# Layer 0's last tile repacked: 44 of its 78 pairs in free rows, 34 three times in one tile

## The chip, the cores and the metric

The kernel runs on one core of one Trainium2 chip. The metric is device time in microseconds (us) from the first to the last instruction with what lies around it. The runs shown of the kernel before took 635.42 us (median of three, 635.05 to 636.41).

## The reference

A recommendation tower for 512 samples: 39 embedding fields of 16 numbers, three layers of a compressed interaction network (CIN), and a small dense network on top.

```python
e = jnp.stack([tbl_0[ids[:, 0]], ..., tbl_38[ids[:, 38]]], axis=1)      # 512 x 39 x 16
def _cin(x, Ws, bs):
    h = x
    for i, (W, b) in enumerate(zip(Ws, bs)):                            # L = 128 in each layer
        z = jnp.einsum('bfd,bgd->bfgd', x, h)
        cur = relu(jnp.einsum('bfgd,fgl->bld', z, W.reshape(F0, Fk, L)) + b[None, :, None])
        ...                                                             # half of cur is the next h, the rest is output
h = jnp.concatenate([z, dense_ctx], axis=1)
y = relu(relu(h @ W_top1 + b_top1) @ W_top2 + b_top2) @ W_top3
```

In layer 0 both factors are the embeddings, so the product of fields f and g comes twice. The kernel adds the two weights and forms each of the 39 x 40 / 2 = 780 pairs once.

## The kernel before, in words

The 512 samples are cut into 16 chunks of 32 (`CB`), so that a chunk has 32 x 16 = 512 columns (`CN`). A chunk's embeddings are gathered by POOL (L463), written to a buffer in HBM with fields as rows (`xT`, 59 rows of 512 columns a chunk, with some repeated at the end) and loaded again, in two arrangements.

*Layer 0.* The pair of field f and field f+k, for offsets k = 0 to 19, is a row. Three offsets (`J0`) of 39 fields make a tile of 117 rows (`R0`), and 20 offsets make 7 tiles (`T0`); the last holds offsets 18 and 19, so 78 pairs, and 39 rows with zero weight. `xa` holds row f three times, `xb` tile by tile rows f + 3t + j. Their product (`product0`, L265) is `z0`. For TensorE it is split: ScalarE rounds it to fp32r (hi, `split0`, L891), POOL subtracts (lo, `rest0`, L273), and TensorE does three passes a tile (`layer0`, L738): w_lo x hi, w_hi x hi and w_hi x lo, 21 passes of 128 x 512 for a chunk. The weights' two parts lie in `w0_sb`. The first two chunks go in plain fp32 (`float_layer0`, L720).

*Layers 1 and 2.* Here h (64 rows, held twice) is multiplied by rows of x that are repeated over partitions (`xrep`), in five groups of four tiles, g = 0 to 4. Half of the tiles go in fp32 (`zf`, L560, TensorE L777), half are split in three passes like layer 0 (`zs` or `zb`, `hl` and `hlb`, L588, L484, TensorE L753).

*The order.* Each engine has a written order, in pairs of chunks; engines meet at semaphores. TensorE does layer 1 of chunk c, layer 0 of c+1, layer 2 of c. VectorE does the products of layer 1 of c, then (`next_products`, L265) the first two products of layer 0 of chunk c+2, for which it waits for `x0_loaded`, then those of layer 2. POOL does the other two products and all rests of layer 0, and the gathers.

*SyncE's queue* issues all plain loads, one after the other. In a steady chunk: the load of `xa` and seven of `xb` (`load_x0`, L354, L356) for chunk c+2, once the products of c+1 are done; the eight early `xrep` loads (groups 0 and 1, double buffered); the store of gathered rows into `xT` (`store_x`, L307), once they have been gathered; the 13 late `xrep` loads (groups 2 to 4, L378), each group once layer 2 is done with its slot (`zs_made` for group 2). Eleven of the 13 have 128 rows, cut as 16 source rows by 8 copies; the last two have 64 rows, 8 by 8. An `xa` or `xb` load has 117 rows, cut as 39 by 3:

```python
def x0_shifted(c, t):
    return bass.AP(tensor=xT, offset=rows_at(c, J0 * t), ap=[[CN, F], [CN, J0], [1, CN]])
```

Of the kernel before, what the change touches and what calls it, by code (L numbers as in the profile page):

```python
# [23 lines left out]
F32 = mybir.dt.float32  # L24
F32R = mybir.dt.float32r
# [5 lines left out]
P = 128  # L31
F = 39
# [33 lines left out]
TOP = 512  # L66
TOP2 = 256
DENSE = 16


def build(nc, table, ids, bases, picks, w0a, w0b, w1s, w1f, w2s, w2f, biases, denseT, wt1, bt1, wt2, bt2, wt3, out):
    ctx = ExitStack()
    with ctx:
        def sb(name, shape, dt=F32):
            return ctx.enter_context(nc.sbuf_tensor(name, shape, dt))
# [17 lines left out]
        xa = sb("xa", [R0, CN])  # L93
        xb = sb("xb", [R0, T0, CN])
# [4 lines left out]
        z0 = sb("z0", [R0, 2, H, CN])  # L99
        hl0 = sb("hl0", [R0, T0, 2, CN], F32R)  # L100
        w0f_sb = sb("w0f_sb", [R0, T0, L])
        zb = sb("zb", [P, H, CN])
        hlb = sb("hlb", [P, 2, H, CN], F32R)
        w0_sb = sb("w0_sb", [R0, 2, T0, L], F32R)
# [20 lines left out]
        w0_in1 = z0[:, 1].rearrange("p h n -> p (h n)")[:, 0:T0 * L]  # L125

        z_first = [z0[:, 0], z0[:, 1], zb[0:R0], zf[0:R0, 0]]

        z_second = [z0[:, 0], z0[:, 1], results[0:R0, 1:1 + H], results[0:R0, 1 + H:2 + H]]
# [125 lines left out]
        def xrep_slot(q, g):  # L255
            return q * DOUBLE + g if g < DOUBLE else g + DOUBLE

        def tiles0(k):
            return min(H, T0 - H * k)

        def product0(eng, k, dst):

            n = tiles0(k)
            made = z0_made if k else z00_made
            eng.tensor_tensor(dst[:, 0:n, :], xb[:, H * k:H * k + n, :],  # L265
                              xa[:].unsqueeze(1).to_broadcast([R0, n, CN]), ALU.mult).then_inc(made, 1)

        def rest0(eng, c, k):

            n = tiles0(k)  # L270

            eng.wait_ge(hi0_made, (c - 2) * K0 + (k + 1))
            eng.tensor_tensor(hl0[:, H * k:H * k + n, 1, :], z0[:, k % 2, 0:n, :],  # L273
                              hl0[:, H * k:H * k + n, 0, :].bitcast(F32),
                              ALU.subtract).then_inc(lo0_made, 1)

        @block.sync
        def _(sp):
# [61 lines left out]

            def load_first_x0():

                sp.dma_start(xa[:], x0_rows(0)).then_inc(xa_first, 16)

                sp.sem_inc(x0_loaded, (1 + T0) * 16)
# [12 lines left out]
            def load_xrep(i, q, groups):  # L358

# [80 lines left out]
        def _(pool):  # L440
# [27 lines left out]
            def product(c, k):  # L468
                if k < 2:

                    pool.wait_ge(x0_loaded, (c + 1) * ((1 + T0) * 16))
# [83 lines left out]
        def _(dve):  # L555
# [79 lines left out]
                dve.tensor_tensor(w[1], src, w[0].bitcast(F32), ALU.subtract).then_inc(w_step, 1)  # L635

            dve.wait_ge(w_step, 4)
            for w in (w1_sb, w2_sb):
                dve.tensor_copy(w[HALF:P, 0, NG1 - 1, H - 1, :],
                                w[HALF:P, 1, NG1 - 1, H - 1, :].bitcast(F32)).then_inc(w_step, 1)  # L640

            dve.wait_ge(xa_first, 16)
            for t in range(T0):

                if t < 2 * H and t % H:
                    continue
# [3 lines left out]
                tt = dve.tensor_tensor(z_first[t // H][:, t % H:t % H + n, :], src,  # L650
                                       xa[:].unsqueeze(1).to_broadcast([R0, n, CN]), ALU.mult)
# [6 lines left out]
            def pair(i, first, last):  # L658
                for q in range(2):
                    c = i * 2 + q  # L660

                    def next_products():

                        dve.wait_ge(lo0_made, c * K0)
                        dve.wait_ge(x0_loaded, (c + 3) * ((1 + T0) * 16))
                        product0(dve, 0, z0[:, 0])
                        product0(dve, 1, z0[:, 1])

                    def third_products():
# [36 lines left out]
        def _(pe):  # L706
# [6 lines left out]
            def float_layer0(c, z, bank):  # L713

                for k in range(K0):

                    pe.wait_ge(*((z0_made, c * (K0 - 1) + k) if k else (z00_made, c + 1)))
                    for u in range(tiles0(k)):
                        t = H * k + u
                        mm = pe.matmul(bank[:], w0f_sb[:, t, :], z[k][:, u, :],  # L720
                                       start=(t == 0), stop=(t == T0 - 1))
                    mm.then_inc(hl0_free, 1)

            def layer0(c, bank_read):
# [148 lines left out]
        def _(act):  # L873
# [19 lines left out]
            def split12(layer, c, g):  # L893

# [190 lines left out]
```

## Time and profile before

| | |
|---|---|
| median of three runs | 635.42 us |
| the profiled execution's own time | 636.44 us |
| its span, first to last instruction | 634.6 us |
| instructions | 7697 |
| TensorE (PE), busy | 607.1 us, 96% |
| VectorE (DVE) | 561.0 us, 88% |
| POOL | 445.7 us, 70% |
| ScalarE (ACT) | 296.7 us, 47% |
| moved by the DMA engines | 123.15 MB, 194 GB/s over the span |
| hardware queue q1 | 76.2% of 16 engines' span |
| passes of layer 0 (L738) | 294, 69.5 us busy |
| products of layer 0 on VectorE waiting for `xb` | 4.1 us in six waits |

Busy shares are shares of the span; idle time of an engine that nothing waits for costs nothing. A matmul's span overlaps its neighbours', so the pace of passes is read from start to start. "SPq" is SyncE issuing DMAs. The DMA share is the mean over the 16 DMA engines. Line numbers are those of the kernel before.

### The profile page before, as it was taken

To read this page: it belongs to the slowest core of one execution; us is meant where nothing else is said; L and a number is where in the kernel's file an instruction comes from. 1 tells how busy PE (TensorE), PEld (TensorE's weight loads), DVE (VectorE), ACT (ScalarE), POOL (GpSimd) and SP (SyncE) were. 2 spreads that over 40 slices of the span, in tenths; PEclk is the share of its full clock that TensorE was granted. 3 is DMA by queue.
4 is the path that set the end of the run, shared out by engine and by line. 5 is a ranking of instruction groups with operands and counts; after the bars stand their busy time and mean duration, and the time that the engine had idled before them with its cause. 6 is when DMAs were issued, how large, how long until landed. Compare 5 with 4: busy or idle time off the path is not lost.

```text
span 634.6 us, 7697 instructions
## 1 busy us (share of the span) xinstructions
PE 607.1 (96%) x1956; PEld 367.8 (58%) x1956; DVE 561.0 (88%) x511; ACT 296.7 (47%) x343; POOL 445.7 (70%) x310
## 2 busy tenths in 40 slices
PE   4489899999999999999999999999999999999998
PEld 1135446566666666566666656666666656566553
DVE  0459897999999999999999999999999999989882
ACT  2223454545364454545374554546463544534333
POOL 5768684878888796978888787978888763802120
PEclk9989999999999999999999999999999999999999
DMA  7699979896979697896979697887979795947500
GB/s 237 145 227 245 239 196 245 199 233 160 248 160 241 159 248 207 205 251 158 238 169 251 155 257 179 222 235 169 241 163 248 165 249 152 225 107 194 136 1 0
DMA packets 100937, 123.15 MB, mean 194 GB/s; under 512 B 41453, under 2 KB 44514, under 8 KB 100666
## 3 DMA queue, kind: packets, MB, share of 16 engines
q1 hardware_dynamic: 95802, 121.69, 76.2%
q0 software_dynamic: 5120, 1.29, 1.8%
q8 instruction: 6, 0.10, 0.1%
q14 instruction: 9, 0.07, 0.0%
HBM read 119.95 MB, written 2.98 MB: 194 GB/s over the span
## 4 chain that ended last, share of the span: by engine, by line
PE 79%; POOL 9%; issue 3%; DVE 3%; DMA 3%; SPq 1%; ACT 1%; POOLq 0%; ACTq 0%; DVEq 0%
PE acc L777 37%; PE acc L753 30%; PE acc L738 10%; POOL emb L463 5%; DMA emb<-table,rows_first 1%; POOL hlb L484 1%; DMA xT<-emb 1%; DVE zf L560 1%; PE zs L861 1%; DMA xb<-xT 1%; POOL z L265 1%; POOL hl L273 1%; SPq L356 1%; DVE zs L560 1%; DVE z L265 1%
## 5 line engine op out<-in xcount | busy, mean ns | idle before, releaser
L753 PE MATMUL acc<-hl,w_sb 128*128 128x512 f32 x640 | 235.2, 489 | 1.4 <-ACT hl L909 0.8
L560 DVE TENSOR_TENSOR zf<-xrep,h 128x1024 f32<-128x1024 f32 x160 | 193.7, 1211 | 19.1 <-ACT h L879 18.8
L909 ACT CAST hl<-zs 128x1024 fp32r<-128x1024 f32 x112 | 113.6, 1014 | 178.4 <-DVE zs L560 143.0
L753 PEld LDWEIGHTS acc<-hl,w_sb 128*128 128x128 f32 x640 | 120.4, 189 | 96.0 <-issue 60.6
L484 POOL TENSOR_TENSOR hlb<-zb,hlb 128x1024 fp32r<-128x1024 f32 x48 | 114.1, 2377 | 80.7 <-ACT hlb L902 80.3
L463 POOL DMA_INDIRECT emb<-table,rows_sb x130 | 131.2, 1009 | 39.2 <-issue 34.7
L777 PE MATMUL acc<-zf,w1f_sb 128*128 128x512 f32 x320 | 151.3, 595 | 3.2 <-DVE zf L560 3.2
L777 PE MATMUL acc<-zf,w2f_sb 128*128 128x512 f32 x320 | 151.0, 594 | 2.3 <-DVE zf L560 2.3
L273 POOL TENSOR_TENSOR hl<-z,hl 117x1024 fp32r<-117x1024 f32 (+1 forms) x56 | 118.6, 2119 | 37.5 <-ACT hl L891 37.5
L588 DVE TENSOR_TENSOR hl<-zs,hl 128x1024 fp32r<-128x1024 f32 x112 | 136.3, 1217 | 8.0 <-ACT hl L909 7.3
L560 DVE TENSOR_TENSOR zs<-xrep,h 128x1024 f32<-128x1024 f32 x112 | 136.7, 1221 | 0.0
L777 PEld LDWEIGHTS acc<-zf,w1f_sb 128*128 128x128 f32 x320 | 60.4, 189 | 49.7 <-issue 42.1
L777 PEld LDWEIGHTS acc<-zf,w2f_sb 128*128 128x128 f32 x320 | 59.8, 189 | 50.4 <-issue 39.2
L879 ACT ACTIVATE h<-acc,bias_sb 64x512 f32<-64x512 f32 x64 | 41.6, 650 | 80.7 <-PE acc L753 59.6
L753 PE MATMUL acc<-hlb,w_sb 128*128 128x512 f32 x288 | 73.9, 392 | 1.1 <-POOL hlb L484 1.1
L902 ACT CAST hlb<-zb 128x1024 fp32r<-128x1024 f32 x48 | 50.4, 1050 | 49.0 <-DVE zb L560 31.5
L738 PE MATMUL acc<-hl,w_sb 117*128 117x512 f32 x294 | 69.5, 391 | 0.0
L738 PEld LDWEIGHTS acc<-hl,w_sb 117*128 117x128 f32 x294 | 55.2, 188 | 12.2
L753 PEld LDWEIGHTS acc<-hlb,w_sb 128*128 128x128 f32 x288 | 54.0, 188 | 13.9 <-POOL hlb L484 1.6
L560 DVE TENSOR_TENSOR zb<-xrep,h 128x1024 f32<-128x1024 f32 x48 | 58.2, 1212 | 3.5 <-POOL hlb L484 3.5
L891 ACT CAST hl<-z 117x1024 fp32r<-117x1024 f32 (+1 forms) x56 | 52.7, 940 | 2.1 <-DVE z L265 1.1
L265 POOL TENSOR_TENSOR z<-xb,xa 117x1024 f32<-117x1024 f32 (+1 forms) x28 | 51.5, 1840 | 0.1
(54 smaller groups left out, 213.1 us busy)
## 6 DMA issues: line engine op xcount, KB each, us to landing
xrep<-xT SPq DMA_DIRECT2D x304, 256.0 KB, 5.4
xb<-xT SPq DMA_DIRECT2D x105, 234.0 KB
xrep<-xT SPq DMA_DIRECT2D x32, 128.0 KB
xa<-xT SPq DMA_DIRECT2D x16, 234.0 KB
emb<-table,rows_sb POOLq DMA_INDIRECT x130
xT<-emb SPq DMA_DIRECT2D x16, 72.0 KB, 2.3
pre_dram<-xrep SPq DMA_DIRECT2D x1, 1024.0 KB, 7.9
xrep<-pre_dram SPq DMA_DIRECT2D x1, 1024.0 KB, 9.3
```

The lines of the kernel that those rows point to most:

```text
L265: eng.tensor_tensor(dst[:, 0:n, :], xb[:, H * k:H * k + n, :], xa[:].unsqueeze(1).to_broadcast([R0, n, CN]), ALU.mult).then_inc(made, 1)
L273: eng.tensor_tensor(hl0[:, H * k:H * k + n, 1, :], z0[:, k % 2, 0:n, :], hl0[:, H * k:H * k + n, 0, :].bitcast(F32), ALU.subtract).then_in ...
L463: pool.indirect_dma_start(out=emb[0:n, q, g, :], out_offset=None, in_=table, in_offset=bass.IndirectOffsetOnAxis(ap=rows[0:n, g:g + 1], ax ...
L484: pool.tensor_tensor(hlb[:, 1], zb[:], hlb[:, 0].bitcast(F32), ALU.subtract).then_inc(lob_made, 1)
L560: dve.tensor_tensor(dst, in0, h_of[layer][:].unsqueeze(1).to_broadcast([P, H, CN]), ALU.mult).then_inc(made, 1)
L588: dve.tensor_tensor(hl[:, n % HL_RING, 1], zs[:, n % 2], hl[:, n % HL_RING, 0].bitcast(F32), ALU.subtract).then_inc(lo_made, 1)
L738: mm = pe.matmul(bank[:], w0_sb[:, part_w, t, :], hl0[:, t, part_z, :], start=(t == 0 and part_w == 1), stop=(t == T0 - 1 and part_z == 1))
L753: mm = pe.matmul(bank[:], w[:, part_w, g, u, :], parts[:, part_z, u, :], start=False, stop=(stop and u == H - 1))
L777: mm = pe.matmul(bank[:], wf[:, g, u, :], zf[:, slot, u, :], start=(g == 0 and u == 0), stop=False)
L891: act.copy(hl0[:, H * k:H * k + n, 0, :], z0[:, k % 2, 0:n, :]).then_inc(hi0_made, 1)
L902: act.copy(hlb[:, 0], zb[:]).then_inc(hib_made, 1)
L909: act.copy(hl[:, made[0] % HL_RING, 0], zs[:, made[0] % 2]).then_inc(hi_made, 1)
```

## The change

Layer 0's 128 partitions have 11 rows free beside the 117 (`STAR` = 11). For the split chunks (from the third on), 44 of the last tile's 78 pairs, those of fields 0 to 10 with the fields 18 to 21 places on, go into these free rows of tiles 0 to 3 (`STAR_TILES` = 4). The other 34 pairs, of fields 11 to 20, fill 10 rows (`LAST_A`) by 4, with zero weights where a pair doesn't exist, and these 40 rows stand three times in the last tile: 120 rows (`LAST_ROWS`). The first copy's value is replaced by lo and gets w_hi, the second is hi with w_hi, the third hi with w_lo. So one pass gives the tile's three terms; layer 0 has 19 passes in place of 21. The other three edits follow from this: the loads, `hl0` with one slot for the last tile, and the weights' layout (`w0_sb` is built from a tile more, w_lo of the third copy being added into the last tile).

```diff
@@ load_x0
-                sp.dma_start(xa[:], x0_rows(c)).then_inc(x0_loaded, 16)
-                for t in range(T0):
-                    sp.dma_start(xb[:, t, :], x0_shifted(c, t)).then_inc(x0_loaded, 16)
+                sp.dma_start(xa[0:R0, :], x0_rows(c)).then_inc(x0_loaded, 16)
+                if known(c, 1):
+                    for t in range(T0):
+                        sp.dma_start(xb[0:R0, t, :], x0_shifted(c, t)).then_inc(x0_loaded, 16)
+                    return
+
+                star = bass.AP(tensor=xT, offset=rows_at(c, 0), ap=[[CN, STAR], [1, CN]])
+                sp.dma_start(xa[R0:P, :], star).then_inc(x0_loaded, 16)
+                for t in range(T0 - 1):
+                    sp.dma_start(xb[0:R0, t, :], x0_shifted(c, t)).then_inc(x0_loaded, 16)
+                star = bass.AP(tensor=xT, offset=rows_at(c, J0 * (T0 - 1)),
+                               ap=[[CN, STAR], [CN, STAR_TILES], [1, CN]])
+                sp.dma_start(xb[R0:P, 0:STAR_TILES, :], star).then_inc(x0_loaded, 16)
+
+                src = bass.AP(tensor=xT, offset=rows_at(c, STAR),
+                              ap=[[0, COPIES * STAR_TILES], [CN, LAST_A], [1, CN]])
+                sp.dma_start(xa_last[:], src).then_inc(x0_loaded, 16)
+                src = bass.AP(tensor=xT, offset=rows_at(c, STAR + J0 * (T0 - 1)),
+                              ap=[[CN, STAR_TILES], [CN, LAST_A], [1, CN]])
+                for p0 in range(0, LAST_ROWS, LAST_PAIRS):
+                    sp.dma_start(xb[p0:p0 + LAST_PAIRS, T0 - 1, :], src).then_inc(x0_loaded, 16)
@@ product0
-            eng.tensor_tensor(dst[:, 0:n, :], xb[:, H * k:H * k + n, :],
-                              xa[:].unsqueeze(1).to_broadcast([R0, n, CN]), ALU.mult).then_inc(made, 1)
+            rows = R0 if known(c, 1) else rows0(k)
+            a = xa_last if k == K0 - 1 and not known(c, 1) else xa
+            eng.tensor_tensor(dst[0:rows, 0:n, :], xb[0:rows, H * k:H * k + n, :],
+                              a[0:rows, :].unsqueeze(1).to_broadcast([rows, n, CN]), ALU.mult).then_inc(made, 1)
@@ rest0
+            rows = slice(0, LAST_PAIRS)
+            eng.tensor_tensor(hi0(k)[rows], z0[rows, k % 2, 0:1, :], hi0(k)[rows].bitcast(F32),
                               ALU.subtract).then_inc(lo0_made, 1)
@@ vector, once
+            dve.tensor_tensor(w0_sb[:, 0, T0 - 1, :], w0_sb[:, 0, T0 - 1, :].bitcast(F32), w0_sb[:, 1, T0, :].bitcast(F32),
+                              ALU.add).then_inc(w_step, 1)
@@ tensor, layer0
                     pe.wait_ge(hi0_made, (c - 2) * K0 + (k + 1))
+                    if k == K0 - 1:
+
+                        pe.wait_ge(lo0_made, (c - 2) * K0 + (k + 1))
+                        pe.matmul(bank[:], w0_sb[0:LAST_ROWS, 0, T0 - 1, :], hl0[0:LAST_ROWS, T0 - 1, :], start=False,
+                                  stop=True).then_inc(hl0_free, 1)
+                        continue
@@ scalar, split0
-                act.copy(hl0[:, H * k:H * k + n, 0, :], z0[:, k % 2, 0:n, :]).then_inc(hi0_made, 1)
+                rows = rows0(k)
+                act.copy(hi0(k)[0:rows], z0[0:rows, k % 2, 0:n, :]).then_inc(hi0_made, 1)
```

On SyncE, where the rows of a chunk are loaded ahead of the early `xrep` loads and the store of x, this stands before:

```order
L354 DMA xa<-xT 117x1x512
L356 DMA xb<-xT 117x1x512 x7
L378 DMA xrep<-xT 128x1x512 x8
L307 DMA xT<-emb 128x9x16
L307 DMA xT<-emb 96x16
```

and this after the change:

```order
L384 DMA xa<-xT 117x1x512
L391 DMA xa<-xT 11x512
L393 DMA xb<-xT 117x1x512 x6
L396 DMA xb<-xT 11x2048
L400 DMA xa_last<-xT 120x1x512
L404 DMA xb<-xT 40x1x512 x3
L426 DMA xrep<-xT 128x1x512 x8
L337 DMA xT<-emb 128x9x16
L337 DMA xT<-emb 96x16
```

Eight loads have become 13, and what was queued behind them stands in the same order behind them. On TensorE, in the steady loop, the end of layer 1, layer 0 of the next chunk and the start of layer 2 (`ISA` and `REGISTER_ALU` rows only prepare waits) before:

```order
L753 MATMUL acc1<-hl,w1_sb 128x512 x7
L731 ISA
L738 MATMUL acc0<-hl0,w0_sb 128x512 x6
L731 REGISTER_ALU
L738 MATMUL acc0<-hl0,w0_sb 128x512 x6
L731 REGISTER_ALU
L738 MATMUL acc0<-hl0,w0_sb 128x512 x6
L731 REGISTER_ALU
L738 MATMUL acc0<-hl0,w0_sb 128x512 x3
L747 REGISTER_ALU
L774 REGISTER_ALU
L777 MATMUL acc1<-zf,w2f_sb 128x512 x2
```

and after the change:

```order
L808 MATMUL acc1<-hl,w1_sb 128x512 x7
L781 ISA
L794 MATMUL acc0<-hl0,w0_sb 128x512 x6
L781 REGISTER_ALU
L794 MATMUL acc0<-hl0,w0_sb 128x512 x6
L781 REGISTER_ALU
L794 MATMUL acc0<-hl0,w0_sb 128x512 x6
L781 REGISTER_ALU
L785 MATMUL acc0<-hl0,w0_sb 128x512
L802 REGISTER_ALU
L829 REGISTER_ALU
L832 MATMUL acc1<-zf,w2f_sb 128x512 x2
```

The last three passes have become one, on a line of its own.

## Rows read from the trace of the kernel before

**Rows 1.** The page: busy time of TensorE, and the DMA engines in 40 slices

```profile
PE 607.1 (96%) x1956; PEld 367.8 (58%) x1956; DVE 561.0 (88%) x511; ACT 296.7 (47%) x343; POOL 445.7 (70%) x310
...
DMA  7699979896979697896979697887979795947500
```

**Rows 2.** VectorE's timeline: start us, us, what [idle before <-releaser]

```profile
105.15 1.23 DVE L265 TENSOR_TENSOR z<-xb,xa 117x1024 f32<-117x1024 f32 x1 [0.87 <-DMA xb<-xT]
...
138.48 2.36 DVE L265 TENSOR_TENSOR z<-xb,xa 117x1024 f32<-117x1024 f32 x2
...
210.11 2.36 DVE L265 TENSOR_TENSOR z<-xb,xa 117x1024 f32<-117x1024 f32 x2 [1.16 <-DMA xb<-xT]
...
315.70 2.36 DVE L265 TENSOR_TENSOR z<-xb,xa 117x1024 f32<-117x1024 f32 x2 [0.17 <-DMA xb<-xT]
...
318.40 1.22 DVE L560 TENSOR_TENSOR zf<-xrep,h 128x1024 f32<-128x1024 f32 x1 [0.33 <-ACT h L879]
...
386.21 2.35 DVE L265 TENSOR_TENSOR z<-xb,xa 117x1024 f32<-117x1024 f32 x2
...
492.67 1.22 DVE L265 TENSOR_TENSOR z<-xb,xa 117x1024 f32<-117x1024 f32 x1 [0.27 <-DMA xb<-xT]
...
527.89 1.22 DVE L265 TENSOR_TENSOR z<-xb,xa 117x1024 f32<-117x1024 f32 x1
```

**Rows 3.** Waits of the run: us in total, times, longest us

```profile
DVE w_sb L635 <- ACT w_sb L955: 10.3, 1, 10.3
...
PE acc L777 <- DVE zf L560: 5.4, 6, 2.8
...
DVE z L265 <- DMA xb<-xT: 4.1, 6, 1.2
```

**Rows 4.** SyncE's timeline (SPq: its DMA issues), the steady part

```profile
184.95 10.01 SPq L378 DMA_DIRECT2D xrep<-xT  x13
...
291.08 9.68 SPq L378 DMA_DIRECT2D xrep<-xT  x13
...
302.09 7.00 SPq L356 DMA_DIRECT2D xb<-xT  x7
...
309.29 5.58 SPq L378 DMA_DIRECT2D xrep<-xT  x8
...
324.65 1.63 SPq L307 DMA_DIRECT2D xT<-emb  x3
...
326.59 9.72 SPq L378 DMA_DIRECT2D xrep<-xT  x13
...
392.63 1.63 SPq L307 DMA_DIRECT2D xT<-emb  x3
```

**Rows 5.** Windows: us, busy of PE, PEld, DVE, ACT, POOL, PEclk, DMA share, GB/s

```profile
293.00:301.00 8.00, 8.00 (x29) 5.23 (x28) 7.36 (x8) 4.27 (x6) 7.53 (x5) 1.00 1.02 255
...
307.00:309.00 2.00, 2.00 (x8) 1.24 (x7) 2.00 (x3) 1.34 (x3) 1.84 (x2) 1.00 0.80 236
...
561.20:561.80 0.60, 0.60 (x3) 0.24 (x2) 0.60 (x1) 0.00 (x0) 0.00 (x0) 1.00 0.53 150
...
561.80:562.40 0.60, 0.60 (x4) 0.33 (x2) 0.60 (x2) 0.00 (x0) 0.00 (x0) 1.00 0.46 140
```

**Rows 6.** TensorE's timeline, end of layer 2 and layer 0

```profile
299.85 1.55 PE L753 MATMUL acc<-hlb,w_sb 128*128 128x512 f32 x6
...
301.24 1.02 PE L777 MATMUL acc<-zf,w1f_sb 128*128 128x512 f32 x2
...
316.53 4.97 PE L738 MATMUL acc<-hl,w_sb 117*128 117x512 f32 x21
...
321.33 1.02 PE L777 MATMUL acc<-zf,w2f_sb 128*128 128x512 f32 x2
```

**Rows 7.** POOL's timeline, the rest of the last tile

```profile
302.37 1.28 POOL L273 TENSOR_TENSOR hl<-z,hl 117x512 fp32r<-117x512 f32 x1 [0.20 <-ACT hl L891]
```

**Rows 8.** Windows as in rows 5, TensorE's granted clock

```profile
43.00:46.40 3.40, 3.40 (x7) 1.89 (x6) 3.40 (x4) 1.96 (x2) 0.62 (x1) 0.50 1.04 234
```

More of the change, by code:

```diff
@@ L68 @@
 DENSE = 16
+STAR = P - R0
+STAR_TILES = 4
+LAST_A = 10
+LAST_PAIRS = LAST_A * STAR_TILES
+COPIES = 3
+LAST_ROWS = COPIES * LAST_PAIRS
+X0_FIRST = 1 + T0
+X0_DMAS = 2 + (T0 - 1) + 1 + 1 + COPIES
 def build(nc, table, ids, bases, picks, w0a, w0b, w1s, w1f, w2s, w2f, biases, denseT, wt1, bt1, wt2, bt2, wt3, out):
@@ L92, in build @@
         emb = sb("emb", [P, 2, NG, D])
-        xa = sb("xa", [R0, CN])
-        xb = sb("xb", [R0, T0, CN])
+        xa = sb("xa", [P, CN])
+        xb = sb("xb", [P, T0, CN])
+        xa_last = sb("xa_last", [LAST_ROWS, CN])
         xrep = sb("xrep", [P, NG1 + DOUBLE, G, CN])
@@ L98, in build @@
         hl = sb("hl", [P, HL_RING, 2, H, CN], F32R)
-        z0 = sb("z0", [R0, 2, H, CN])
-        hl0 = sb("hl0", [R0, T0, 2, CN], F32R)
-        w0f_sb = sb("w0f_sb", [R0, T0, L])
+        z0 = sb("z0", [P, 2, H, CN])
+        hl0 = sb("hl0", [P, 2 * T0 - 1, CN], F32R)
+        w0f_sb = sb("w0f_sb", [P, T0 + 2, L])
         zb = sb("zb", [P, H, CN])
         hlb = sb("hlb", [P, 2, H, CN], F32R)
-        w0_sb = sb("w0_sb", [R0, 2, T0, L], F32R)
+        w0_sb = sb("w0_sb", [P, 2, T0 + 1, L], F32R)
         w1_sb = sb("w1_sb", [P, 2, NG1, H, L], F32R)
@@ L124, in build @@
         w0f = w0f_sb[:].rearrange("p t l -> p (t l)")
[L125 to L129 removed]
+        w0_in1 = xb[:].rearrange("p t n -> p (t n)")[:, 0:(T0 + 2) * L]
+        z_first = [z0[0:R0, 0], z0[0:R0, 1], zb[0:R0], zf[0:R0, 0]]
+        z_second = [z0[0:R0, 0], z0[0:R0, 1], results[0:R0, 1:1 + H], results[0:R0, 1 + H:2 + H]]
         pick_sb = direct2[0:R0, 0:PICKS]
@@ L256, in xrep_slot, with rows0, hi0, lo0 @@
             return q * DOUBLE + g if g < DOUBLE else g + DOUBLE
+        def rows0(k):
+            return LAST_ROWS if k == K0 - 1 else P if H * k < STAR_TILES else R0
+        def hi0(k):
+            return hl0[:, H * k:H * k + tiles0(k), :]
+        def lo0(k):
+            return hl0[:, T0 + H * k:T0 + H * (k + 1), :]
+        def x0_count(c):
+            return ((c + 1) * X0_FIRST if known(c, 0, 1) else (c - 1) * X0_DMAS + 2 * X0_FIRST) * 16
         def tiles0(k):
             return min(H, T0 - H * k)
-        def product0(eng, k, dst):
+        def product0(eng, c, k, dst):
             n = tiles0(k)
+            rows = R0 if known(c, 1) else rows0(k)
+            a = xa_last if k == K0 - 1 and not known(c, 1) else xa
             made = z0_made if k else z00_made
-            eng.tensor_tensor(dst[:, 0:n, :], xb[:, H * k:H * k + n, :],
-                              xa[:].unsqueeze(1).to_broadcast([R0, n, CN]), ALU.mult).then_inc(made, 1)
+            eng.tensor_tensor(dst[0:rows, 0:n, :], xb[0:rows, H * k:H * k + n, :],
+                              a[0:rows, :].unsqueeze(1).to_broadcast([rows, n, CN]), ALU.mult).then_inc(made, 1)
         def rest0(eng, c, k):
@@ L272, in rest0 @@
             eng.wait_ge(hi0_made, (c - 2) * K0 + (k + 1))
-            eng.tensor_tensor(hl0[:, H * k:H * k + n, 1, :], z0[:, k % 2, 0:n, :],
-                              hl0[:, H * k:H * k + n, 0, :].bitcast(F32),
+            if k < K0 - 1:
+                rows = rows0(k)
+                eng.tensor_tensor(lo0(k)[0:rows], z0[0:rows, k % 2, 0:n, :], hi0(k)[0:rows].bitcast(F32),
+                                  ALU.subtract).then_inc(lo0_made, 1)
+                return
+            rows = slice(0, LAST_PAIRS)
+            eng.tensor_tensor(hi0(k)[rows], z0[rows, k % 2, 0:1, :], hi0(k)[rows].bitcast(F32),
                               ALU.subtract).then_inc(lo0_made, 1)
@@ L341, in load_first_x0 @@
             def load_first_x0():
-                sp.dma_start(xa[:], x0_rows(0)).then_inc(xa_first, 16)
-                sp.sem_inc(x0_loaded, (1 + T0) * 16)
+                sp.dma_start(xa[0:R0, :], x0_rows(0)).then_inc(xa_first, 16)
+                sp.sem_inc(x0_loaded, X0_FIRST * 16)
             def load_x0(i, q):
@@ L469, in product @@
                 if k < 2:
[L471 removed]
+                    pool.wait_ge(x0_loaded, x0_count(c))
                 if not (known(c, 2) and k < 2):
@@ L664, in next_products @@
                         dve.wait_ge(lo0_made, c * K0)
-                        dve.wait_ge(x0_loaded, (c + 3) * ((1 + T0) * 16))
-                        product0(dve, 0, z0[:, 0])
-                        product0(dve, 1, z0[:, 1])
+                        dve.wait_ge(x0_loaded, x0_count(c + 2))
+                        product0(dve, c + 2, 0, z0[:, 0])
+                        product0(dve, c + 2, 1, z0[:, 1])
                     def third_products():
-                        dve.wait_ge(x0_loaded, 3 * ((1 + T0) * 16))
-                        product0(dve, 0, z0[:, 0])
-                        product0(dve, 1, z0[:, 1])
+                        dve.wait_ge(x0_loaded, x0_count(2))
+                        product0(dve, 2, 0, z0[:, 0])
+                        product0(dve, 2, 1, z0[:, 1])
                     in_1 = {0: third_products} if known(c, 1) else None
@@ L680, in pair @@
                     if known(c, 0):
-                        dve.wait_ge(x0_loaded, 2 * ((1 + T0) * 16))
+                        dve.wait_ge(x0_loaded, x0_count(1))
                         for k in range(K0):
-                            product0(dve, k, z_second[k])
+                            product0(dve, 1, k, z_second[k])
                     else:
@@ L735, in layer0 @@
                             pe.wait_ge(lo0_made, (c - 2) * K0 + (k + 1))
-                        for u in range(n):
+                        for u in range(H):
                             t = H * k + u
-                            mm = pe.matmul(bank[:], w0_sb[:, part_w, t, :], hl0[:, t, part_z, :],
-                                           start=(t == 0 and part_w == 1),
-                                           stop=(t == T0 - 1 and part_z == 1))
+                            mm = pe.matmul(bank[:], w0_sb[0:rows0(k), part_w, t, :], hl0[0:rows0(k), T0 * part_z + t, :],
+                                           start=(t == 0 and part_w == 1), stop=False)
                     mm.then_inc(hl0_free, 1)
@@ L809, in _ @@
             for t in range(T0):
-                pe.matmul(xb_banks[t], pick_sb[:, PICK_STEP * t:PICK_STEP * t + R0], xa[:], start=True,
+                pe.matmul(xb_banks[t], pick_sb[:, PICK_STEP * t:PICK_STEP * t + R0], xa[0:R0, :], start=True,
                           stop=True).then_inc(picked, 1)
-            pe.wait_ge(w_step, 6)
+            pe.wait_ge(w_step, 7)
             float_layer0(0, z_first, next(banks))
@@ L890, in split0 @@
                     act.wait_ge(z0_made, c * (K0 - 1) + k)
-                act.copy(hl0[:, H * k:H * k + n, 0, :], z0[:, k % 2, 0:n, :]).then_inc(hi0_made, 1)
+                rows = rows0(k)
+                act.copy(hi0(k)[0:rows], z0[0:rows, k % 2, 0:n, :]).then_inc(hi0_made, 1)
             def split12(layer, c, g):
@@ L1033 @@
     w0 = a["L0_rec_W0"].reshape(F, F, L)
-    w0a = np.zeros((F, J0, T0, L), w0.dtype)
-    w0b = np.zeros((F, J0, T0, L), w0.dtype)
+    w0a, w0b = np.zeros((2, P, T0 + 2, L), w0.dtype)
     f = np.arange(F)
@@ L1038 @@
         t, j = divmod(k, J0)
-        w0a[:, j, t] = w0[f, (f + k) % F]
+        at = t if t < T0 - 1 else T0 + 1
+        w0a[j:R0:J0, at] = w0[f, (f + k) % F]
         if k:
-            w0b[:, j, t] = w0[(f + k) % F, f]
+            w0b[j:R0:J0, at] = w0[(f + k) % F, f]
+    offset = J0 * (T0 - 1)
+    for i, t in np.ndindex(STAR, STAR_TILES):
+        w0a[R0 + i, t], w0b[R0 + i, t] = w0[i, i + offset + t], w0[i + offset + t, i]
+    for copy, v, u in np.ndindex(COPIES, STAR_TILES, LAST_A):
+        one, other = STAR + u, STAR + u + offset + v
+        if other < F:
+            at = (copy * STAR_TILES + v) * LAST_A + u, T0 - 1 if copy < 2 else T0
+            w0a[at], w0b[at] = w0[one, other], w0[other, one]
     p = np.arange(P)
@@ L1062 @@
         "picks": picks.reshape(R0, PICKS),
-        "w0a": w0a.reshape(R0, T0, L),
-        "w0b": w0b.reshape(R0, T0, L),
+        "w0a": w0a,
+        "w0b": w0b,
         "w1s": w12[0][0],
```

10 lines of the change are left out of this document (5 added, 5 removed).

## The prediction

> **What bounds the kernel now.** I read the page first, then the waits, then the timelines of VectorE, SyncE and TensorE over one chunk, then short windows of the DMA engines. The page shows three things near full at once: PE at 96%, DVE at 88% over the whole span, and the DMA row at 6 to 9 tenths [rows 1]. So the question is which of them a chunk waits for last. The steady chunks take 35.4 us each: VectorE starts the layer-0 products of one chunk after the other at 138.48 and, eleven chunks on, at 527.89, that is 389.41 / 11 [rows 2]. TensorE works almost without a gap, but VectorE's products for chunk c+2 (L265) wait for `xb` in part of the chunks: 0.87, 1.16, 0.17 and 0.27 us there [rows 2], 4.1 us in six waits over the run [rows 3]; twice more (138.48, 527.89) it starts with no idle time to speak of.
>
> That the wait is short doesn't make the transfer cheap. SyncE starts the 13 late `xrep` loads at 291.08, then the `xa` load, the seven `xb` loads at 302.09 and eight early `xrep` loads at 309.29 [rows 4], all on one queue with no gap. VectorE gets its `xb` at 315.70, 24.62 us after the first of them; in the chunk from 184.95 it is 25.16 [rows 2, 4]. The queues are full through that stretch (share 1.02, 255 GB/s) [rows 5]. After it comes a second leg: two products (2.36), a wait of 0.33 for `h`, seven operations of VectorE from 318.40 up to `zs` of group 2, for which SyncE waits, and SyncE begins the next late loads at 326.59 [rows 2, 4]. The store of x, which waits for the gathers, is issued by 326.28, so it arrives at about the same time. 24.6 + 10.9 is the period. **A chunk is now a ring through the DMA queues and VectorE**, with TensorE's own work about as long. What TensorE gains is worth nothing if this ring gets longer.
>
> **TensorE's part.** 21 passes of layer 0 run from 316.53 to the next line's start at 321.33: 0.229 us each [rows 6]. The change makes them 19, so 0.457 us less in each of 14 chunks, 6.4 us in all. 128 or 120 rows in place of 117 change no pass: it streams 512 columns either way (six of L753 with 128 rows take 1.39 us, from 299.85 to the next line at 301.24, 0.232 each) [rows 6]. The single pass now waits for `lo0_made` of the last tile before it starts; POOL made that rest at 302.37 to 303.65, 13 us ahead of the layer [rows 7]. Of what stands behind it on TensorE nothing is held.
>
> **Edits that I cost at nothing.** Products, splits and rests on 128 or 120 rows: their time follows the elements of a row (128x1024 takes 1.22 us on DVE, 117x1024 takes 1.22 to 1.23) [rows 2], and all counts stay. At the start, `w0a` and `w0b` grow from 409.5 to 576 KB and VectorE does one more 128-element add; both end under the 10.3 us that VectorE waits for ScalarE's weight casts [rows 3]; the price if that cover went would be about 1.4 us (2 x 0.17 MB at 255 GB/s).
>
> **The loads: this is the term that decides.** Before, 8 loads of 234 KB bring a chunk's rows. Now there are 13: one of 11 rows for `xa`, six of 117 for `xb`, one of 11 rows x 8 KB, `xa_last` with 120 rows, and three of 40 rows. That is (11 + 44 + 120 + 120 - 117) = 178 more pieces of 2 KB. What they cost depends on how they spread. Two places of the trace speak of it. From 307 to 309 the queues hold work (`xb` is awaited until 315.70), and yet the share is 0.80 at 236 GB/s; the 117-row loads run there, cut as 39 x 3, and 13 of 16 engines are 0.81 [rows 5]. From 561.2 to 562.4 only the last two 64-row `xrep` loads are left, cut in the program as 8 groups of 8 copies: share 0.53 and 0.46, eight engines of 16 [rows 5]. Two such loads together would fill all 16 if each took engines of its own, so they share the same eight. I read from this that a load runs on as many engines as divide its outermost count, and that loads of that kind pile up on the same ones. The page "DMA: Bandwidth & Descriptors" of the Trainium skill says it so, in "Why a DMA increments its semaphore by 16 and not by 1": the largest number up to 16 that divides the outermost sizes of both sides, taken from the lowest engine up. The two windows agree (0.80, 0.53).
>
> The three new 40-row loads have an outermost count of 4 (`STAR_TILES`). By that reading each runs on 4 engines, 10 pieces on each, and all three on the same ones. On the busiest engines one chunk's x0 loads are now 8 x 9 = 72 pieces; after, 9 + 1 + 54 + 4 + 10 + 30 = 108. A piece takes an engine 0.113 us where few run (236 GB/s over 13, or 145 GB/s over 8) and 0.128 us where all 16 do (255 GB/s is 125 pieces per us) [rows 5]. I take 0.12, as other loads run beside them: **36 x 0.12 = 4.3 us later per chunk**. The low bound is the even spread, 178 pieces at 115 to 125 per us: 1.5 us. The high bound is 36 x 0.128 = 4.6. SyncE needs between 0.54 us (a store) and 1.0 us (an `xb` load) for each of the five further loads [rows 4], 2.7 to 5 us; it ends its `xb` issues 6.6 us ahead of the landing (309.09), so this stays mostly under the queues.
>
> **The sum, against the profiled execution (636.44 us, span 634.6).** Twelve loads land 4.3 later: +51.6. Off that goes the slack of loads that land early now. The store starts 8.95 us after a landing that VectorE waited for (315.70, 324.65); at 386.21 VectorE started and the store followed after only 6.42 (392.63), so that load had been there some 2.4 us [rows 2, 4]. By the same reading the others have 0 to 2.1; in all about 6.5: -6.5. The second leg loses its waits for `h` (0.3 in a chunk, as TensorE is ahead then): -3.3. The two loads before the steady part: one is waited for already (0.87 us at 105.15), +4.3, one has perhaps 1.3 of slack, +3. Behind the last load TensorE leads again and keeps the gain of one chunk, -0.5. Sum +48.6: 685 profiled. The profiled execution stands 1.0 above the median 635.42, so **684 us**. TensorE's 6.4 are absent, as it waits for VectorE some 3.5 us in each chunk.
>
> **Rivals.**
> 1. *The new loads spread evenly*, or over nearly all engines. Then 1.5 per load: 18.0 - 5.2 (slack) - 2.2 + 1.5 + 0.5 - 0.5 = +12, **648 us**. For it: the sources of the new loads could be cut otherwise than I read. Against it: both windows of partial share.
> 2. *Faster: the loads stay hidden.* The gain of TensorE shows in full: 635.4 - 6.4 = **629 us**. For it: in half of the chunks VectorE doesn't wait for `xb`, SyncE issues the longer group behind everything urgent, and TensorE is at 96%. It decides if the landing moves by less than the slack, under about 0.5 us on average. Against it: 1.5 us is the least that 356 KB cost at the rate of a full queue, and direct waits for `xb` stand at 210.11, 315.70 and 492.67 [rows 2].
> 3. *TensorE's clock falls.* It fell once, in a stretch that follows a wait of TensorE for VectorE (2.8 us is the longest of those waits) [rows 3]: the windows show 0.50 from 43.0 to 46.4 us [rows 8]. If it fell in each chunk now that TensorE waits 3 to 4 us, 3.4 us at 1.2 GHz would cost it 1.7 us of work in each chunk. It has about that much to spare, so I add nothing; were half of it to come through in 13 chunks, it would be +11: **695 us**.
> 4. *SyncE becomes the limit* with 1 us per issue: 5 us less the few that are hidden comes out between 1.5 and 4.7, within the range.
>
> The Trainium skill, on the same page under "Rules for kernel authors", advises one 128-partition transfer over several on parts of the partitions. This trace has no such pair to compare.
>
> **How the numbers follow.** Loads on few engines, VectorE waits for them: 0.72 (of which the clock takes 0.07). Even spread: 0.14. Hidden, faster: 0.09. No change, gains and losses cancelling: 0.05. A measurement of this kernel can tell about 0.2% (1.3 us) from no change. Faster 0.09, same 0.05, slower 0.86. The likeliest case alone reaches from 670 (0.113 a piece, more slack) to 697 (0.128, some of the clock). The range takes in the even spread: 645 to 697.
>
> **What the changed profile would show.** (a) 266 passes on layer 0's line in place of 294, 0.229 us apart. (b) VectorE's products wait for `xb` in every chunk, 3 to 4 us, where they waited 0.2 to 1.2. (c) Behind the x0 loads a stretch with a share clearly below 0.8. (d) SyncE's first late load to VectorE's products: 28 to 29 us instead of 24.6; period about 39. (e) PE's busy share near 90%. The prediction is wrong if the wait for `xb` stays under 1 us (then rival 2), if the 24.6 grow by only 1.5 (rival 1), or if VectorE waits for something that isn't `xb`.

## The result, and the profile after

The changed kernel takes **686.36 us** (median of four runs, 683.6 to 687.86), the kernel before on the same chip 635.23. The ratio is 1.0805 (95% interval 1.0771 to 1.0839): 8% slower. The profiled execution has a span of 681.8 us in place of 634.6, 47.2 more.

The page of the changed kernel: busy time of TensorE and VectorE, the granted clock, the shares by engine of the chain that ended last.

```profile
PE 619.9 (91%) x1928; PEld 365.7 (54%) x1928; DVE 561.6 (82%) x512; ACT 296.7 (44%) x343; POOL 438.9 (64%) x310
...
PEclk9989997999999998999989799999999899999999
...
SPq 38%; DMA 17%; DVE 17%; PE 12%; issue 11%; POOL 4%; ACT 1%; DVEq 0%; POOLq 0%; ACTq 0%
...
L290 DVE TENSOR_TENSOR z<-xb,xa 128x1024 f32<-128x1024 f32 (+1 forms) x30 | 35.5, 1224 | 56.8 <-DMA xb<-xT 56.8
```

TensorE has 28 passes fewer and is at 91% where it was at 96% [rows 1]. VectorE's products, now on line 290, waited 56.8 us for `xb`; before it was 4.1 [rows 3]. The chain that ended last runs through SyncE's issues and DMA for more than half of the span.

The waits of VectorE and TensorE that matter (us in total, times, longest):

```profile
DVE z L290 <- DMA xb<-xT: 56.8, 14, 6.2
...
PE acc L832 <- DVE zf L608: 37.4, 18, 6.5
```

All 14 repacked chunks wait. TensorE waits 37.4 us for VectorE's products, most of it at the start of layer 2, in place of 5.4 [rows 3]. That is far more than the 6.4 us of work that it saves.

SyncE's timeline over one chunk of the changed kernel:

```profile
307.77 1.66 SPq L337 DMA_DIRECT2D xT<-emb  x3
312.92 9.65 SPq L426 DMA_DIRECT2D xrep<-xT  x13
322.92 0.88 SPq L384 DMA_DIRECT2D xa<-xT  x1
323.91 0.46 SPq L391 DMA_DIRECT2D xa<-xT  x1
324.48 6.02 SPq L393 DMA_DIRECT2D xb<-xT  x6
330.70 0.36 SPq L396 DMA_DIRECT2D xb<-xT  x1
331.26 0.82 SPq L400 DMA_DIRECT2D xa_last<-xT  x1
332.29 2.22 SPq L404 DMA_DIRECT2D xb<-xT  x3
334.71 5.49 SPq L426 DMA_DIRECT2D xrep<-xT  x8
```

VectorE's timeline at the products, in the first and the last steady chunk, in this one and its neighbours:

```profile
147.56 2.36 DVE L290 TENSOR_TENSOR z<-xb,xa 128x1024 f32<-128x1024 f32 x2 [3.64 <-DMA xb<-xT]
...
302.37 2.45 DVE L290 TENSOR_TENSOR z<-xb,xa 128x1024 f32<-128x1024 f32 x2 [2.76 <-DMA xb<-xT]
...
341.99 2.36 DVE L290 TENSOR_TENSOR z<-xb,xa 128x1024 f32<-128x1024 f32 x2 [4.94 <-DMA xb<-xT]
...
381.70 2.36 DVE L290 TENSOR_TENSOR z<-xb,xa 128x1024 f32<-128x1024 f32 x2 [4.89 <-DMA xb<-xT]
...
576.21 2.36 DVE L290 TENSOR_TENSOR z<-xb,xa 128x1024 f32<-128x1024 f32 x2 [4.09 <-DMA xb<-xT]
```

From the first late `xrep` load (312.92) to the products (341.99) it is 29.07 us, where the kernel before took 24.62 and 25.16 in the chunks shown [rows 2, 4]. Over the eleven steady chunks the mean is 28.5 us against 24.4, so 4.1 more. The last load was issued by 334.51, 7.5 us ahead of the products, so SyncE isn't what the landing waits for. The period is (576.21 - 147.56) / 11 = 38.97 us against 35.40.

The chain of waits shows the ring itself, in order of time (start, us, what):

```profile
309.26 1.21 DVE hl L636
310.48 1.13 DVE zf L608
311.60 1.15 DVE zs L608
312.92 0.59 SPq L426
...
333.08 0.67 SPq L404
333.85 8.11 DMA xb<-xT
341.99 0.06 DVE z L290
```

VectorE's `zs` of group 2 lets SyncE begin, SyncE issues without a gap up to the last x0 load, DMA ends it, VectorE goes on. The store of x (307.77 to 309.43) is now done 3.5 us ahead of the next late loads, so it doesn't hold them.

### The profile page after: what moved, and what is told of

The parts are those of the page before. It is cut to its first block, busy times and chain, and to the rows that moved or that the text cites. A ratio compares the mean times of both kernels' runs of the same rounds, so it can differ in the third digit from the quotient of the medians.

```text
span 681.8 us, 7786 instructions
## 1 busy us (share of the span) xinstructions
PE 619.9 (91%) x1928; PEld 365.7 (54%) x1928; DVE 561.6 (82%) x512; ACT 296.7 (44%) x343; POOL 438.9 (64%) x310
## 4 chain that ended last, share of the span: by engine, by line
SPq 38%; DMA 17%; DVE 17%; PE 12%; issue 11%; POOL 4%; ACT 1%; DVEq 0%; POOLq 0%; ACTq 0%
SPq L426 15%; DMA xb<-xT 14%; SPq L393 11%; DVE zf L608 7%; PE acc L832 5%; DVE zs L608 5%; PE acc L808 5%; SPq L404 3%; DVE hl L636 3%; POOL emb L511 3%; DVE z L290 3%; SPq L384 2%; SPq L400 2%; SPq L337 2%; DMA emb<-table,rows_first 1%
## 5 line engine op out<-in xcount | busy, mean ns | idle before, releaser
L832 PE MATMUL acc<-zf,w2f_sb 128*128 128x512 f32 x320 | 161.8, 630 | 33.4 <-DVE zf L608 33.1
L808 PEld LDWEIGHTS acc<-hl,w_sb 128*128 128x128 f32 x640 | 122.3, 194 | 106.4 <-issue 55.8
L511 POOL DMA_INDIRECT emb<-table,rows_sb x130 | 125.1, 962 | 38.2 <-issue 35.2
L300 POOL TENSOR_TENSOR hl<-z,hl 128x1024 fp32r<-128x1024 f32 (+1 forms) x42 | 100.2, 2387 | 71.7 <-ACT hl L947 57.4
L290 DVE TENSOR_TENSOR z<-xb,xa 128x1024 f32<-128x1024 f32 (+1 forms) x30 | 35.5, 1224 | 56.8 <-DMA xb<-xT 56.8
L947 ACT CAST hl<-z 128x1024 fp32r<-128x1024 f32 (+2 forms) x56 | 52.6, 940 | 33.0 <-DVE z L290 32.4
L794 PE MATMUL acc<-hl,w_sb 128*128 128x512 f32 (+1 forms) x252 | 59.9, 391 | 0.0
L794 PEld LDWEIGHTS acc<-hl,w_sb 128*128 128x128 f32 (+1 forms) x252 | 47.4, 188 | 10.4
```

Of the source, the lines that this page charges most:

```text
L290: eng.tensor_tensor(dst[0:rows, 0:n, :], xb[0:rows, H * k:H * k + n, :], a[0:rows, :].unsqueeze(1).to_broadcast([rows, n, CN]), ALU.mult). ...
L300: eng.tensor_tensor(lo0(k)[0:rows], z0[0:rows, k % 2, 0:n, :], hi0(k)[0:rows].bitcast(F32), ALU.subtract).then_inc(lo0_made, 1)
L511: pool.indirect_dma_start(out=emb[0:n, q, g, :], out_offset=None, in_=table, in_offset=bass.IndirectOffsetOnAxis(ap=rows[0:n, g:g + 1], ax ...
L794: mm = pe.matmul(bank[:], w0_sb[0:rows0(k), part_w, t, :], hl0[0:rows0(k), T0 * part_z + t, :], start=(t == 0 and part_w == 1), stop=False)
L808: mm = pe.matmul(bank[:], w[:, part_w, g, u, :], parts[:, part_z, u, :], start=False, stop=(stop and u == H - 1))
L832: mm = pe.matmul(bank[:], wf[:, g, u, :], zf[:, slot, u, :], start=(g == 0 and u == 0), stop=False)
```

## The experiments

Two theories stood against the one of the prediction, **A** (each load runs on as many engines as divide its outermost count, and the busiest engine sets the landing): **B**, only the bytes count; **C**, the time in which SyncE issues the loads counts.

**Loads alone, added to the kernel before.** Both kernels get three loads of 40 rows for each chunk from the third on, into a buffer that nothing reads; the waits for `x0_loaded` count them. They differ in how the source is cut.

```diff
+        extra = sb("extra", [120, CN])
@@ load_x0, c from 2
+                src = bass.AP(tensor=xT, offset=rows_at(c, 29), ap=[[CN, 4], [CN, 10], [1, CN]])   # b_10eng: [CN, 10], [CN, 4]
+                for p0 in (0, 40, 80):
+                    sp.dma_start(extra[p0:p0 + 40, :], src).then_inc(x0_loaded, 16)
```

> The kernel before, with three further loads of 40 rows (240 KB in all, as 4 groups of 10 rows) behind the xb loads of each chunk from the third on, into a buffer that nothing reads; the products wait for them too. Theory A (each load runs on as many engines as divide its outermost count, and the busiest engine sets the landing): 30 pieces of 2 KB more on four engines, 3.6 us a chunk, about 672 us; VectorE waits 3 to 4 us for xb in each chunk. Theory B (only bytes count): 0.95 us a chunk, about 642 us. Theory C (SyncE's issue time, 0.7 to 1.0 us for each load): 2 to 3 us a chunk, 655 to 665 us, and the same as b_10eng.

> The same three loads of 40 rows with the same bytes, cut as 10 groups of 4 rows. Theory A: 12 pieces more on ten engines, 1.4 us a chunk, about 647 us, 25 us below b_4eng. Theories B and C: no difference from b_4eng.

Measured: **671.12 us** (ratio 1.0568, 1.0536 to 1.0599) cut as 4 groups of 10, **639.02 us** (1.0076, 1.0049 to 1.0103) cut as 10 groups of 4. Bytes and the number of issues are the same, and 32 us lie between. B and C can't give a difference; C would even have the second slower, as its three issues take longer (2.58 us in place of 2.25). The waits of VectorE for these loads, of the one and of the other:

```profile
DVE z L270 <- DMA extra<-xT: 47.9, 14, 5.6
```

```profile
DVE z L270 <- DMA extra<-xT: 13.9, 13, 2.2
```

So three loads of this cut cost by themselves some 36 us of the 51 that the change costs.

That the cut sets the number of engines can also be counted. The packets of the whole run, in the kernel before, b_4eng and b_10eng:

```profile
DMA packets 100937, 123.15 MB, mean 194 GB/s; under 512 B 41453, under 2 KB 44514, under 8 KB 100666
...
DMA packets 102786, 126.60 MB, mean 189 GB/s; under 512 B 41621, under 2 KB 44682, under 8 KB 102514
...
DMA packets 103038, 126.60 MB, mean 199 GB/s; under 512 B 41873, under 2 KB 44934, under 8 KB 102766
```

The 42 added loads (three in each of 14 chunks) bring 168 packets under 512 B in b_4eng and 420 in b_10eng: 4 and 10 for each load. And near the end of a chunk's queue a share of a quarter shows, that is four of 16 engines, where b_10eng ends on about half (windows as in rows 5; b_4eng, then b_10eng):

```profile
333.50:335.00 1.50, 1.00 (x3) 0.52 (x4) 1.50 (x3) 0.00 (x0) 1.50 (x1) 1.00 0.26 96
...
323.50:324.50 1.00, 1.00 (x6) 0.82 (x5) 1.00 (x2) 0.55 (x1) 0.00 (x0) 1.00 0.54 146
```

b_10eng came out 8 us below what A forecast. Its products start 25.2 us after the first late load in the mean of the steady chunks, 0.7 us later than before, where 12 x 0.12 gives 1.4; in 7 of these 11 VectorE had not waited for `xb` before, so part of it had room.

**The changed kernel with its last tile cut otherwise.** Rows of the last tile go field first, so the source has 10 groups of 4. `xa_last` needs three loads for it, and there are 15 loads in place of 13.

```diff
-                              ap=[[0, COPIES * STAR_TILES], [CN, LAST_A], [1, CN]])
-                sp.dma_start(xa_last[:], src).then_inc(x0_loaded, 16)
+                              ap=[[CN, LAST_A], [0, STAR_TILES], [1, CN]])
+                for p0 in range(0, LAST_ROWS, LAST_PAIRS):
+                    sp.dma_start(xa_last[p0:p0 + LAST_PAIRS, :], src).then_inc(x0_loaded, 16)
...
-                              ap=[[CN, STAR_TILES], [CN, LAST_A], [1, CN]])
+                              ap=[[CN, LAST_A], [CN, STAR_TILES], [1, CN]])
```

> The changed kernel with the last tile's 40 rows in the order field first, so that its loads are cut as 10 groups of 4; xa_last then needs three loads, 15 in all. Theory A: 92 pieces on the busiest engine in place of 108, 1.9 us less a chunk, about 661 us. Theory B: no change from 686. Theory C: two loads more, 1.3 to 2 us more a chunk, 700 us or above.

Measured: **656.27 us** (1.0332, 1.0315 to 1.0349), 30 below the changed kernel with two loads more. B and C are out as the main cause here too. C seems to have a part in what is left, though. SyncE's and VectorE's timelines of this kernel:

```profile
285.61 2.62 SPq L401 DMA_DIRECT2D xa_last<-xT  x3
288.44 2.54 SPq L405 DMA_DIRECT2D xb<-xT  x3
```

```profile
293.22 1.23 DVE L290 TENSOR_TENSOR z<-xb,xa 128x1024 f32<-128x1024 f32 x1 [2.36 <-DMA xb<-xT]
```

The last issue ends at 290.98, the products begin 2.24 us later, where 7.5 us lay between in the changed kernel. So once the loads are spread, the landing follows SyncE's last issue closely.

**What TensorE's gain is worth.** Once two passes are taken away alone, and once they are put back alone.

```diff
@@ p_19: the kernel before, layer0
-                    for part_w, part_z in ((1, 0), (0, 0), (0, 1)):
+                    for part_w, part_z in ((1, 0), (0, 0), (0, 1)) if k < K0 - 1 else ((0, 1),):
@@ a_21: the changed kernel, layer0
+                        for n in range(3):
+                            mm = pe.matmul(bank[:], w0_sb[0:LAST_ROWS, 0, T0 - 1, :], hl0[0:LAST_ROWS, T0 - 1, :],
+                                           start=False, stop=(n == 2))
+                        mm.then_inc(hl0_free, 1)
```

> The kernel before, whose last tile goes through TensorE in its third term only (w_hi x lo; the terms w_lo x hi and w_hi x hi of this tile are left out): 19 passes, no other edit. If TensorE sets the pace, the full 6.4 us show: 629 us. If the ring of loads, VectorE's products and the next loads sets it, most of it is lost: 632 to 635 us, and VectorE's wait for xb grows from 4.1 us in all.

> The changed kernel with the last tile's pass run three times (its terms are counted threefold), so 21 passes as before, 0.457 us more of TensorE's work in each of 14 chunks. If the gain of TensorE is masked by VectorE's wait for the loads: 686 us, no change. If TensorE's work or its clock is on the path: up to 6.4 us more, 692 us.

p_19: **632.60 us** (0.9975, 0.9952 to 0.9999), against 634.42 for the kernel before in that comparison. So 1.8 of the 6.4 us arrive, and by the interval 3.0 at most. VectorE's wait for `xb` is 4.9 us in seven waits. a_21: **688.86 us** (1.0836, 1.0815 to 1.0856). That lies 0.003 above the changed kernel's ratio, less than the intervals, but not nothing, so both ran again side by side:

> The changed kernel itself, beside a_21_again on the same chip: 684 to 688 us, ratio 1.08 to the kernel before.

> The changed kernel with the last tile's pass run three times, as a_21. a_21's ratio lay 0.003 above the changed kernel's of another call, less than their intervals. If two passes more cost nothing, the two runs here agree within their intervals; if the 6.4 us of TensorE's work came through in full, the ratio would be 0.010 higher.

The changed kernel 685.15 us (1.0832, 1.0751 to 1.0913), the one with 21 passes 688.19 us (1.0831, 1.0754 to 1.0908). The ratios agree, while the medians lie 3.0 us apart, and the intervals are wider than the 6.4 us in question. The traces say more: the period of the steady chunks is 38.97 and 39.14 us with 19 passes (the changed kernel, after_again) and 39.44 and 39.35 us with 21 (a_21, a_21_again). So some 0.3 of the 0.46 us a chunk seem to come through even here. They come in the leg from the late loads to the products (28.5 and 28.7 against 29.0 and 28.9 us); the second leg is 10.5 us in all four. How TensorE's work reaches that leg, no run shows.

**The wait, split.** The 13 loads stay; their order and what is waited for change. VectorE's two products need `xa` and tiles 0 to 3; tiles 4 to 6 are POOL's, later. They get a semaphore of their own and stand last in the group.

```diff
+        x0_rest = sem("x0_rest")
@@ load_x0: xa, its free rows, tiles 0 to 3, their free rows, then
+                for t in range(2 * H, T0 - 1):
+                    sp.dma_start(xb[0:R0, t, :], x0_shifted(c, t)).then_inc(x0_rest, 16)
-                sp.dma_start(xa_last[:], src).then_inc(x0_loaded, 16)
+                sp.dma_start(xa_last[:], src).then_inc(x0_rest, 16)
...
-                    sp.dma_start(xb[p0:p0 + LAST_PAIRS, T0 - 1, :], src).then_inc(x0_loaded, 16)
+                    sp.dma_start(xb[p0:p0 + LAST_PAIRS, T0 - 1, :], src).then_inc(x0_rest, 16)
@@ gpsimd, product, k == 2
+                    pool.wait_ge(x0_rest, x0_rest_count(c))
```

> The changed kernel with the same 13 loads, in two groups: xa, tiles 0 to 3 and their free rows first, on one semaphore, which VectorE's products wait for; tiles 4 and 5 and the last tile behind them on another, which only POOL's products wait for. If VectorE's wait for the last loads is what lengthened the ring: its wait goes, and the next bound is the queues' own length (276 pieces on the busiest engines, then the store): 665 to 680 us. If that bound is loose, as the 3 to 5 us suggest by which the store ends ahead now, 640 to 655 us. If the wait isn't the cause: 686 us.

> The split wait and the last tile's rows in 10 groups of 4 (15 loads). The busiest engine has 260 pieces a chunk in place of 276: 1.9 us a chunk less than v2_split_wait where the queues bind, 640 to 655 us; if it reaches TensorE's own pace, 629 to 635 us, below the kernel before.

> The kernel before with the split wait: VectorE waits for xa and tiles 0 to 3, POOL for tiles 4 to 6. VectorE's 4.1 us of waits for xb go; the store of x, which follows the last landing, stays within 0.3 us of setting the next late loads in part of the chunks. 631 to 635 us.

| | median, us | ratio to the kernel before |
|---|---|---|
| changed kernel, split wait (v2_split_wait) | 633.67 | 0.9985 (0.9968 to 1.0001) |
| and 10 groups of 4, 15 loads (v3_split_spread) | 632.15 | 0.9950 (0.9932 to 0.9968) |
| kernel before, split wait (v1_before_split) | 633.09 | 0.9971 (0.9957 to 0.9984) |

With every load of the change still there, the split alone takes off some 52 us. VectorE's wait for the loads in v2_split_wait is

```profile
DVE z L295 <- DMA xb<-xT: 0.4, 1, 0.4
```

So the loss came through this one wait. My expectation for v2_split_wait missed: I thought that the queues with 36 pieces more on four engines would set 640 to 680 us. SyncE's timeline of it:

```profile
289.53 9.66 SPq L434 DMA_DIRECT2D xrep<-xT  x13
...
322.31 1.69 SPq L342 DMA_DIRECT2D xT<-emb  x3
324.49 0.58 SPq L434 DMA_DIRECT2D xrep<-xT  x1
```

From the first late load to the store it is 32.78 us; before it was 33.57 (291.08 to 324.65) [rows 4]. But the store waits for the gathers, not for the queue to be empty (in the kernel before, 90.1 us in 11 waits):

```profile
SPq L302 <- DMA emb<-table,rows_sb: 90.1, 11, 10.8
```

The four busiest engines do end later. Windows at the end of this chunk's queue, in the kernel before (two) and in v2_split_wait:

```profile
322.00:323.00 1.00, 1.00 (x4) 0.38 (x2) 1.00 (x2) 0.00 (x0) 0.38 (x1) 1.00 0.53 138
323.50:325.50 2.00, 2.00 (x8) 1.13 (x6) 2.00 (x3) 1.54 (x2) 1.32 (x1) 1.00 0.00 0
...
322.00:323.00 1.00, 1.00 (x5) 0.52 (x3) 1.00 (x2) 0.94 (x1) 0.93 (x1) 1.00 0.26 96
```

In v2_split_wait a quarter of the engines still works when the store is issued at 322.31. Over the eleven steady chunks the last 2 KB packet ahead of the next late loads ends 31.4 us after the first late load in the kernel before, and 35.4 us in v2_split_wait. So the 36 pieces cost their 4 us there too. They don't lengthen the period, since the store and the next late loads don't wait for these four engines. But 35.4 us is about the period (35.1), so little room is left on them.

How much of the gain is the change's own? The split alone takes 1.6 us off the kernel before (v1_before_split). Against that kernel, v2_split_wait is no faster (633.67 against 633.09 us), and v3_split_spread is 0.9 us faster, with intervals that overlap. In the profiled executions the steady period is 35.37, 35.11 and 35.05 us for the three, so up to 0.3 of the 0.46 us a chunk shows there; the medians don't confirm it. v3_split_spread has the lowest median of all, 0.5% below the kernel before. There the store ends 2.2 us ahead of the late loads again, and VectorE waits for `h`, that is for TensorE and ScalarE, at the start of layer 2:

```profile
321.67 1.68 SPq L342 DMA_DIRECT2D xT<-emb  x3
325.55 1.96 SPq L435 DMA_DIRECT2D xrep<-xT  x3
```

```profile
314.49 2.35 DVE L295 TENSOR_TENSOR z<-xb,xa 128x1024 f32<-128x1024 f32 x2
317.36 1.22 DVE L618 TENSOR_TENSOR zf<-xrep,h 128x1024 f32<-128x1024 f32 x1 [0.52 <-ACT h L945]
```

## Why the prediction came out

The forecast was 684 us, the result 686.36, and the mechanism is the one that it named: VectorE's products wait for loads that run on few engines. That the numbers lie as close as this is in part luck, as three terms missed by 2 to 4 us, not all the same way.

- *The ring.* Right. The chain of waits after the change goes `zs`, late loads, x0 loads, `xb`, products.
- *TensorE's 6.4 us absent.* Not borne out as it stands. In the kernel before, 1.8 us arrive (p_19, at most 3.0). In the changed kernel the traces of a_21 point to some 0.3 of 0.46 us a chunk, and the medians to 2.5 and 3.0 us in all.
- *Edits costed at nothing.* The products take 1.22 us in the mean, as before, and the pass of 120 rows and the others of layer 0 keep their durations (390 to 393 ns by shape against 391 before). Nothing waits on the last tile's rest.
- *The loads' price, 4.3 us a chunk.* The products started 4.1 us later after the first late load (28.5 against 24.4, means of the steady chunks). By the whole: 3.57 us of period in 11 chunks is 39.2 us of the 47.2. b_4eng and b_10eng show that the cut, not the bytes, made it.
- *The slack, -6.5 us.* It was read from the time between a landing and the store. But the store waits for the gathers, so this time doesn't show when a load landed. If a landing moves by the 4.3 us of the sum, only 0.2 us a chunk were taken off, some 2.5 us in 11 chunks.
- *The start.* Sized too high: 11.6 us expected (two loads before the steady part and the first of the twelve), 9.1 found (147.56 against 138.48). *The end:* 105.6 us behind the last products against 106.7, 1.1 gained where I had 0.5.
- *The second leg.* 10.89 before [rows 2, 4]; from 302.37 to 312.92 it is 10.55. The wait for `h` has gone, as said. In the mean it is 0.5 us shorter (10.96 and 10.46), where the sum had 0.3.
- *Check (c)*, a share clearly below 0.8 behind the x0 loads, holds for about 1 us only, right behind their last issue. While VectorE waits, the share is 1.05 again. At the end of the queue it falls to a quarter:

```profile
335.00:336.00 1.00, 1.00 (x3) 0.38 (x2) 1.00 (x2) 0.00 (x0) 0.87 (x1) 1.00 0.55 115
337.00:342.00 5.00, 5.00 (x24) 4.08 (x23) 0.06 (x2) 1.99 (x3) 2.41 (x4) 1.00 1.05 223
346.00:347.50 1.50, 1.50 (x4) 0.38 (x2) 1.50 (x2) 0.79 (x1) 0.73 (x1) 0.74 0.27 98
```

  (Windows: us, busy of PE, PEld, DVE, ACT, POOL, PEclk, DMA share, GB/s.) The likely reason: the engines that have no x0 pieces left go on to the early `xrep` loads, which stand next in the queue, so they are idle only until these are issued, and the four busiest are left over at the end.
- *The price of a piece*, 0.12 us, fits: 36 pieces move the products by 4.1 us (0.113 each), and 30 in b_4eng by 3.4 (27.8 against 24.4; 0.113 each). It isn't a constant, though. Where only four engines work, 98 GB/s are 24.5 GB/s for each or 0.084 us a piece; with eight it is 0.119 (138 GB/s, the kernel before from 322 to 323), with all 16 it was 0.128.
- *The even spread* (rival 1) is out by b_4eng against b_10eng; *hidden loads* (rival 2) by the 14 waits. *The clock* (rival 3) did fall after such waits: TensorE waits 2.96 us up to 345.54, and in the window from 346.70 the granted clock is 0.50, 1.2 GHz:

```profile
345.54 1.80 PE L832 MATMUL acc<-zf,w2f_sb 128*128 128x512 f32 x3 [2.96 <-DVE zf L608]
```

```profile
346.70:350.10 3.40, 3.40 (x7) 1.88 (x6) 3.40 (x4) 2.21 (x3) 0.10 (x2) 0.50 0.47 80
```

  It didn't fall in every chunk; the mean clock is 0.977 against 0.997. The next products wait for `xb` again (4.89 us before 381.70), so TensorE had spare time there to take the clock's cost from. As the bullet on TensorE's 6.4 us says, such time may not be wholly free. *SyncE as the limit* (rival 4) isn't so in the changed kernel (7.5 us from the last issue to the products); in e_spread it is close to it (2.24).

The Trainium skill, "DMA: Bandwidth & Descriptors", in "Why a DMA increments its semaphore by 16 and not by 1", lets a load run on the largest number of engines up to 16 that divides the outermost sizes of both sides. The runs agree: 4 and 10 small packets for each load cut 4 x 10 and 10 x 4, and 32 us between the two kernels.

## What to carry to other kernels

Before adding loads to a queue, look at who waits for the last of them, and for which of them it needs to wait: a semaphore shared by a whole group made VectorE wait for rows that only POOL read later, and splitting it was worth some 52 us in the changed kernel, where the gain sought was 6. In the kernel before it was worth 1.6. Look at the outermost count of each load as well as its bytes, since it sets how many DMA engines share the work. And where several engines and the queues all take about as long as the period, a gain on one of them is worth little by itself: 1.8 of 6.4 us here, and with the wait split in both kernels 0.9 us at best. A time that moves with the end of a queue, as the store's did, can be set by something else; look at what it waits for before reading the queue from it.

## What the runs showed of the hardware

- Issue time on SyncE depends on the form of the load, not on its bytes: 0.36 us for 11 rows of 8 KB, 0.46 for 11 rows of 2 KB, about 0.67 for 40 rows in 4 groups, and 0.82 to 0.88 for 117 rows in 39 groups.
- Each load of 40 rows adds 4 small packets when cut as 4 groups of 10 and 10 when cut as 10 groups of 4 (168 and 420 for 42 loads), and the first kind is 32 us slower.
- DMA engines that work with few others are faster: 24.5 GB/s each with four at work, 17 with eight (138 GB/s), 16 with all 16 (255 GB/s).
- A mean DMA share of 1.05 can hide that the load which is waited for moves, by its cut, on a quarter of the engines only.
- Where the queues keep up with SyncE, VectorE starts 2.24 us after the last load's issue ends (e_spread, 290.98 to 293.22).
